# Small products woven between TensorE's large ones, five row slots, bias copies earlier, second norms later on ScalarE

## The edit

The row slots become five, slot = chunk number modulo 5, and the unit rows use the last four of them. The counts of a chunk (`hot`) get two buffers. TensorE's order in a turn changes: each large product is followed by half of a small one; the logits of a chunk move into the next turn (those of the last two chunks stay), the ranks to the end of the turn. ScalarE makes the second norms after the first half's scaling and the copy of hT. The bias copies are issued before the load of chunk 4 instead of after those of chunks 10 and 11. The rows of the last two chunks are placed after the unit table; the last four chunks' scatters have semaphores of their own, and GpSimd tells SyncE in one counter how many have landed.

```diff
--- before.py
+++ after.py
...
     PART = CHUNKS - 4
+
+    RING = 5
     assert CHUNKS % UA == 0 and E == 8 and NU <= P and 16 * NROWS < 1 << 24
...
-        row = sb("row", [P, 4, G, ROW])
+        row = sb("row", [P, RING, G, ROW])
...
-        assert GR * BLK == 4 * G
-        got = row[:].rearrange("p r (s j) k -> p (r s) j k", j=BLK)
+
+        assert GR * BLK == 4 * G and (PART - 1) % RING == 1 and GR == 4 * AHEAD
+        got = row[:, 1:5].rearrange("p r (s j) k -> p (r s) j k", j=BLK)
...
             load_x(chunk_of(3))
             for k in range(4, E):
                 load_w(k)
+            biases(0, E)
 
             load_x(chunk_of(4))
             for k in range(4):
                 store_lo(k)
+            with nc.allow_non_contiguous_dma(reason="biases, once"):
+                sp.dma_start(b_dram[:, :, FC], b2).then_inc(s_bias, 16)
...
             load_x(chunk_of(9))
             for k in range(4, E):
                 store_hi(k)
-            load_x(chunk_of(10))
-            biases(0, E // 2)
-            load_x(chunk_of(11))
-            biases(E // 2, E)
-            with nc.allow_non_contiguous_dma(reason="biases, once"):
-                sp.dma_start(b_dram[:, :, FC], b2).then_inc(s_bias, 16)
-            for k in range(12, CHUNKS):
+            for k in range(10, CHUNKS):
                 load_x(chunk_of(k))
...
-                least = entries(2 * PASSES + 1, 0, EARLY, 16 * G * CHUNKS // 4, 16 * G * PART // 4)
+                least = entries(2 * PASSES + 1, 0, EARLY, CHUNKS - PART + 1, 1)
+                for i in range(4):
+                    sp.wait_ge(s_row[i], 16 * G * PART // 4)
 
                 def ready(k):
-                    if k % AHEAD == 0:
-                        sp.wait_ge(s_row[k // AHEAD], 16 * G * CHUNKS // 4)
-                    for i in range(k // AHEAD + 1, 4):
-                        sp.wait_ge(s_row[i], least[k] & 1023)
+                    if k == AHEAD:
+                        sp.wait_ge(s_land, 2)
+                    sp.wait_ge(s_land, least[k] & 7)
...
                     wait_turn(pool, s_rw, 1, t, 1)
-                    r = t.slot(4)
+                    r = t.index % RING
+                    landing = s_row[t.index % 4] if t.index < PART else s_late[t.index - PART]
                     for b in range(G):
                         pool.indirect_dma_start(out=rows, out_offset=bass.IndirectOffsetOnAxis(ap=slot_low[:, r, b:b + 1], axis=0),
                                                 in_=row[:, r, b, :], in_offset=None, bounds_check=NROWS - 1,
-                                                oob_is_err=False).then_inc(s_row[r], 16)
+                                                oob_is_err=False).then_inc(landing, 16)
...
@@ -621,9 +626,13 @@
                 split_lo(k)
 
             pool.sem_inc(s_landed, 1)
+            pool.sem_inc(s_land, 1)
             pool.wait_ge(s_blank, 16 * 2 * (E - 1))
-            for k in range(CHUNKS):
+            for k in range(CHUNKS + 1):
                 scatter_rows(Turn(k // UA, k % UA, UA, CHUNKS))
+                if k > PART:
+                    pool.wait_ge(s_late[k - 1 - PART], 16 * G)
+                    pool.sem_inc(s_land, 1)
...
             def turn(t):
                 norm1(t.back(1), t)
-                norm2(t.back(4), t)
                 times_in(t.back(2), [0])
                 copy_t(t.back(1), s_ht_ps, s_ht, hT, s_gate)
+                norm2(t.back(4), t)
                 times_in(t.back(2), [1])
                 row_weights(t.back(5))
...
                 if t.real:
                     wait_turn(dve, s_rank, 1, t, 1)
-                    return own(dve.tensor_tensor(ranked[:], ps_rank, hot[:, :, 1:G + 1], ALU.mult))
...
+                    dve.tensor_tensor(ranked[:], ps_rank, hot[:, t.slot(2), :, 1:G + 1], ALU.mult).then_inc(s_rread, 1)
...
+
+                if pl.index < CHUNKS - 2:
+                    place_ranks(pl)
                 if one.real:
                     wait_slot(dve, s_x, 16, one, 16)
                     for b in range(0, G // 2, 2):
-                        sums(0, one, xs, b)
-                place_rows(pl, ranks)
+                        sums(0, xs[:, one.slot(4)], b)
+                if pl.index < CHUNKS - 2:
+                    place_rows(pl)
                 if two.real:
-                    if two.index == 2:
+                    if two.index == 3:
 
                         dve.wait_ge(s_wlo_out, 16 * 4)
-                    wait_slot(dve, s_row, 16 * G, two, 0)
+                    left = two.index - RING
+                    if left >= 0:
+                        dve.wait_ge(s_row[left % 4], 16 * G * (left // 4 + 1))
                     wait_turn(dve, s_tout, 2, two, 2)
-                    dve.scalar_tensor_tensor(out=row[:, two.slot(4), :, P:2 * P], in0=t_sum[:], scalar=0.0,
+                    dve.scalar_tensor_tensor(out=row[:, two.index % RING, :, P:2 * P], in0=t_sum[:], scalar=0.0,
                                              in1=xs[:, two.slot(4)], op0=ALU.max, op1=ALU.add).then_inc(s_x1, 1)
...
                 if rt_.real:
                     wait_turn(dve, s_logit, 1, rt_, 1)
+                    if rt_.index == CHUNKS - 1:
+
+                        dve.wait_ge(s_rank, CHUNKS - 1)
                     dve.tensor_tensor(logit[:], ps_logit, bg_s[:].unsqueeze(1).to_broadcast([P, G, E]), ALU.add).then_inc(s_lsum, 1)
...
-                    wait_turn(dve, s_rank, 1, rt_, 0)
-                    dve.tensor_copy(hot[:, :, 0:1], count[:, :, G:G + 1])
+                    dve.tensor_copy(hot[:, rt_.slot(2), :, 0:1], count[:, :, G:G + 1])
...
                     own.sync(hotted)
+
+                    wait_turn(dve, s_rank, 1, rt_, 0)
                     dve.tensor_tensor_scan(count[:].rearrange("p c g -> p (c g)"), keep[:].rearrange("p c g -> p (c g)"),
-                                           hot[:].rearrange("p c g -> p (c g)"), 0.0, ALU.mult, ALU.add).then_inc(s_hot, 1)
+                                           hot[:, rt_.slot(2)].rearrange("p c g -> p (c g)"), 0.0, ALU.mult, ALU.add).then_inc(s_hot, 1)
...
             dve.tensor_copy(table[:], ps_table).then_inc(s_tab, 1)
-            final = Turn((CHUNKS - 1) // UA, (CHUNKS - 1) % UA, UA, CHUNKS)
-            ranks = place_ranks(final)
-            place_rows(final, ranks)
+            last = [Turn(k // UA, k % UA, UA, CHUNKS) for k in (CHUNKS - 2, CHUNKS - 1)]
+            place_ranks(last[0])
+            place_rows(last[0])
...
+            place_ranks(last[1])
+            place_rows(last[1])
...
-                    for k in halves:
-                        rhs = hs[:, t.slot(2), 4 * k:4 * k + 4, :]
+            def product(t, k, out):
+
+                if t.real:
+                    dst, w = (ps_out, adj_out) if out else (ps_in, adj_in)
+                    if not out:
+                        wait_turn(pe, s_h, 2, t, 2)
+                        if t.index == 0:
+                            pe.wait_ge(s_adj, 5)
                         wait_turn(pe, s_tin, 2, t, k - 1)
                         wait_turn(pe, s_tout, 2, t, k - 1)
-                        for dst, w, e in ((ps_in, adj_in, 0), (ps_out, adj_out, 1)):
-                            pe.matmul(dst[:, k], w[:], rhs, start=True, stop=False)
-                            pe.matmul(dst[:, k], ident_r[:], eb_hi[:, e], start=False, stop=False)
-                            last = pe.matmul(dst[:, k], ident_r[:], eb_lo[:, e], start=False, stop=True)
+                    pe.matmul(dst[:, k], w[:], hs[:, t.slot(2), 4 * k:4 * k + 4, :], start=True, stop=False)
+                    pe.matmul(dst[:, k], ident_r[:], eb_hi[:, out], start=False, stop=False)
+                    last = pe.matmul(dst[:, k], ident_r[:], eb_lo[:, out], start=False, stop=True)
+                    if out:
                         last.then_inc(s_prod, 1)
...
+            def gates(t, k):
+                if t.real:
+                    if k == 0:
+                        if t.index == 0:
+                            pe.wait_ge(s_small, 16 * 9)
+
+                        wait_turn(pe, s_sig, 1, t, 0)
+                    wait_turn(pe, s_ht, 2, t, 1 + k)
+                    for b in range(4 * k, 4 * k + 4):
+                        last = pe.matmul(ps_gate[:, b, 0:3], hT[:, b, :], gate_w[:], start=True, stop=True)
+                    if k:
+                        last.then_inc(s_gate, 1)
+
+            def logits(t, k):
+                if t.real:
+                    if k == 0:
+
+                        wait_turn(pe, s_lsum, 1, t, 0)
+                        wait_turn(pe, s_rread, 1, t.back(t.index - ranked_by(t)), 0)
+                    wait_turn(pe, s_h2t, 2, t, 1 + k)
+                    for b in range(4 * k, 4 * k + 4):
+                        last = pe.matmul(ps_logit[:, b, :], h2T[:, b, :], wg_s[:], start=True, stop=True)
+                    if k:
+                        last.then_inc(s_logit, 1)
...
+            LATE = CHUNKS - 2
...
```

(125 more changed lines are left out.)

## The computation

```python
# graph layer on h = layernorm(x)
h_in  = einsum('mn,bnd->bmd', origin * adj, h)
h_out = einsum('mn,bnd->bmd', origin.T * adj, h)
msg_in  = (h_in  + edge_bias)     * sigmoid(h @ gate_weight + bias_gate)
msg_out = (h_out + out_edge_bias) * sigmoid(h @ out_gate_weight + out_bias_gate)
x = x + relu(msg_in + msg_out + h * sigmoid(h @ loop_gate))

# experts on xf = layernorm(x).reshape(-1, 128); Wg [128, 8], W1 [8, 128, 512], W2 [8, 512, 128]
gate_logits = xf @ Wg + bg
top_w, top_i = top_k(gate_logits, 2);  top_w = softmax(top_w)
for e in range(8):
    h = gelu(xf @ W1[e] + b1[e], approximate=False)
    out = out + w_dense[:, e:e + 1] * (h @ W2[e] + b2[e])
x = x + out
```

## The kernel as it stood

| | us |
|---|---|
| median of 3 executions | 771.78 (770.12 to 773.82) |
| profiled execution, its own time | 766.18 |
| span of the profiled execution | 764.4 |
| TensorE (PE) busy | 685.9 (90%) |
| VectorE (DVE) busy | 625.5 (82%) |
| ScalarE (ACT) busy | 515.0 (67%) |
| GpSimd (POOL) busy | 504.8 (66%) |
| first stage, up to the first unit's product | about 279 |

### Profiler output for the unedited kernel

How to read it: one execution, slowest core, us unless ns; L and a number is a source line. 1 busy time by engine, 2 the same in 40 slices (tenths; PEclk the granted TensorE clock), 3 DMA queues, 4 the chain that set the end, 5 groups by cost and what they waited for, 6 DMA issues and landing times.

```text
span 764.4 us, 18892 instructions
## 1 busy us (share of the span) xinstructions
PE 685.9 (90%) x5004; PEld 623.1 (82%) x5004; DVE 625.5 (82%) x2129; ACT 515.0 (67%) x1389; POOL 504.8 (66%) x460
## 2 busy tenths in 40 slices
PE   3879998989996559999999999999999999999990
PEld 2556676667673459999998999999999999999990
DVE  6889986899889548887887888887888888888880
ACT  3888887677884327666676677776677777777760
POOL 1534656355656765655778578886888888888883
PEclk9998876797986559999999999999999999999995
DMA  9465869652622266669857766459664543544310
GB/s 269 139 196 154 306 248 109 76 138 100 227 80 82 102 196 179 189 198 301 239 163 255 253 182 184 142 175 360 213 171 113 152 116 111 139 125 126 85 41 17
DMA packets 100336, 127.07 MB, mean 166 GB/s; under 512 B 37367, under 2 KB 61824, under 8 KB 100240
## 3 DMA queue, kind: packets, MB, share of 16 engines
q1 hardware_dynamic: 81600, 83.41, 39.3%
q0 software_dynamic: 17344, 42.51, 17.0%
q10 hardware_dynamic: 1296, 0.14, 0.1%
HBM read 71.41 MB, written 56.99 MB: 168 GB/s over the span
## 4 chain that ended last, share of the span: by engine, by line
PE 44%; DMA 4%; issue 1%; POOL 1%; SPq 1%; POOLq 0%; DVE 0%
PE bank L1262 7%; PE bank L1264 7%; PE bank L1263 6%; PE bank L1276 6%; PE bank L1277 6%; PE bank L1281 6%; DMA w_t<-w_split 4%; PE bank L1290 3%; PE bank L1252 3%; POOL out_dram L645 1%; SPq L482 0%; POOLq L151 0%; SPq L494 0%; SPq L466 0%; DVE row L1137 0%
## 5 line engine op out<-in xcount | busy, mean ns | idle before, releaser
L767 ACT ACTIVATE act_f<-bank,b_t 128x256 f32<-128x256 f32 x560 | 220.2, 476 | 42.2 <-PE bank L1264 40.4
L648 POOL DMA_INDIRECT rows<-row,to_row x140 | 165.1, 1179 | 75.5 <-DVE row L1137 44.4
L645 POOL DMA_INDIRECT out_dram<-row,to_row x140 | 183.3, 1309 | 47.4 <-issue 36.9
L610 POOL DMA_INDIRECT rows<-row,slot_low x128 | 130.2, 1017 | 91.0 <-DVE row L833 56.0
L1125 DVE TENSOR_TENSOR act_lo<-act_f,act_hi 128x1024 fp32r<-128x1024 f32 x140 | 170.3, 1217 | 0.1
L1262 PE MATMUL bank<-in_hi,w_t 128*128 128x256 f32 x560 | 158.7, 283 | 3.3 <-DMA w_t<-w_split 2.9
L1264 PE MATMUL bank<-in_hi,w_t 128*128 128x256 f32 x560 | 157.7, 282 | 0.0
L1263 PE MATMUL bank<-in_lo,w_t 128*128 128x256 f32 x560 | 157.2, 281 | 0.0
L1276 PE MATMUL bank<-act_hi,w_t 128*128 128x256 f32 x560 | 149.6, 301 | 1.6 <-DMA w_t<-w_split 1.1
L1277 PE MATMUL bank<-act_hi,w_t 128*128 128x256 f32 x560 | 137.5, 280 | 0.0
L775 ACT ACTIVATE y_t<-bank,b_t 128x256 f32<-128x256 f32 x140 | 66.7, 476 | 99.5 <-PE bank L1281 99.5
(11 more groups left out here) (173 smaller groups left out, 1228.5 us busy)
## 6 DMA issues: line engine op xcount, KB each, us to landing
row<-rows SPq DMA_DIRECT2D x140, 260.0 KB, 3.1
w_t<-w_split SPq DMA_DIRECT2D x40, 512.0 KB, 7.4
xs<-in_x_dram SPq DMA_DIRECT2D x16, 512.0 KB, 4.2
rows<-ends_rep SPq DMA_DIRECT2D x14, 260.0 KB, 5.6
b_t<-biases SPq DMA_DIRECT2D x140, 2.5 KB
rows<-row,to_row POOLq DMA_INDIRECT x140
out_dram<-row,to_row POOLq DMA_INDIRECT x140
row<-in_L_ffn_W_dram SPq DMA_DIRECT2D x4, 512.0 KB, 8.3
```

Source lines behind the costliest of these rows:

```text
L610: pool.indirect_dma_start(out=rows, out_offset=bass.IndirectOffsetOnAxis(ap=slot_low[:, r, b:b + 1], axis=0), in_=row[:, r, b, :], in_offs ...
L645: pool.indirect_dma_start(out=out_rows, out_offset=at, in_=got[:, g, j, P:2 * P], in_offset=None, bounds_check=TOKENS - 1, oob_is_err=Fals ...
L648: pool.indirect_dma_start(out=rows, out_offset=at, in_=got[:, g, j, :], in_offset=None, bounds_check=NROWS - 1, oob_is_err=False).then_inc ...
L767: last = act.activation(act_f[:, s, c, :], ps_h[s][:, c, :], ACT.Gelu, bias=b_t[:, w, c:c + 1])
```

## Expected

VectorE was taken to pace the routing stage's turns, with TensorE the next bound. 14 us gained in front, less about 1 us each for late scatters and early biases, gave 12 to 14 us: 771.8 to about 759 us, range 751 to 768.

## Timing with the edit

Change in run time: -1.1%.

The changed kernel takes 761.24 us (median of 10 executions, 758.44 to 764.44) against 770.31 us for the kernel before in the same comparison (10 executions, 764.09 to 773.82): a ratio of 0.9886, 95% interval 0.9854 to 0.9917, 1.1% faster. The profiled execution of after took 762.17 us with a span of 760.4 us. The profiled execution of before (766.18 us, span 764.4 us) was one of its quickest, so the two traces differ by 4.0 us only, and the other 5 us of the medians cannot be looked up in them.

What follows compares the result with a forecast made beforehand.

Steps and rivals of the forecast that it cites:

- The waits for the row slots: Routing stage: a fifth slot and moving the bias copies take nearly all 14 us of slot waits off VectorE's path.
- always just late: Routing stage: eight scatters plus landing take 13.9 us, a whole turn, so four slots never empty in time.
- TensorE as the next bound: Routing stage, 60 to 240 us: TensorE busy 168.6 of 180 us, so only 11.4 us can go without better clock.
- small products between large ones: TensorE's turns: the weaving should raise its clock, 0.73 to 0.86, or close its gaps a little.
- hT copied before the second norms: ScalarE's order in a turn: should raise TensorE's clock or close its gaps a little; no separate size given.
- Early bias copies: Start of the routing stage: the copies may hold chunk 4's load, costing 1 us.
- Chunk 14 behind the table: Tail: last rows land at 296 us, not 287, delaying unit 8's load and SyncE's queue; 0 to 2 us lost.

## Review

### Why the prediction was right

The direction and the size held: 759 us with a range of 751 to 768 us was forecast, and 761.24 us was measured. The gain was 9.1 us against 12 to 14 us forecast (the terms of that sum, 14 less 1 less 0 to 2, give 11 to 13). That it came so near is in part luck: the turns gave 19.6 us instead of 14, and start and end took back 15.6 us instead of 1 to 3.

**Main cause.** In the first stage VectorE paces a turn with some 12.4 us of work, and the waits that made a turn 14.15 us long are gone: a turn is 12.52 us, VectorE is busy 119.68 of the 120 us from 80 to 200 us (104.59 before), and the twelve turns from x1 of chunk 3 to x1 of chunk 15 give 19.6 us, nearly all of it VectorE's idle time (20.2 us before, 1.5 after). The fifth row slot is needed for it: with VectorE again waiting for the scatter of the chunk four before, and all else as changed, the kernel took 770.19 us against 770.70 us for the kernel before. But the slot is not enough alone. With the 4-byte bias copies back in the middle of the stage the kernel took 774.43 us, and with ScalarE's second norms first 786.24 us. Taking back any one of these three parts undoes the whole gain, so their shares cannot be added.

**The waits for the row slots, 14 us.** It was said that eight scatters and their landing (13.9 us) fill a turn, that the bias copies make it worse, and that a fifth slot and the move of the copies take nearly all of it. The mechanism was right: no such wait is left. But "always just late" was too strong: before the change 10.7 of the 14.0 us were three waits at 110 to 160 us, around the bias copies, one of them 7.49 us long, and the other four came to 3.3 us. And the term was mis-sized, 14 us for 19.6 us: the rest of VectorE's idle time, which the forecast left standing, went with it. With the four-slot wait back the slot wait itself was 4.6 us, but the turns lost 10.1 us, as VectorE's waits for TensorE and ScalarE grew by 3.4 us beside it. That a late VectorE makes those late who then hold VectorE fits this; it was not tested by itself.

**TensorE as the next bound, at most 11.4 us without a better clock.** It was said that TensorE, busy for 168.6 of 180 us, sets the next bound, and that small products between large ones should raise its clock. This step failed. TensorE's busy time from 60 to 240 us was 155.0 us after, 168.6 before, at a granted clock of 0.94 to 1.00 instead of 0.73 to 0.86, and it never set the turn. Its busy time was no floor, since it shrank with the better clock. The forecast looked to the weaving for that, but the weaving did not lift the bound: with the small products behind the pairs the clock was 0.94 from 80 to 200 us and a turn 12.62 us, and the kernel took 761.74 us. With the products woven and the four-slot wait back the clock was 0.93. So the clock rose with either order, and which part raised it was not tested. The weaving, first in the change's name, is worth nothing measurable in time.

**hT copied before the second norms, to close TensorE's gaps "a little".** Under-sized. The gates read hT, and woven gates stand ahead of a large product, so a late hT makes that product late, then ScalarE's second half, then VectorE. With the old order on ScalarE a turn is 14.26 us. The two edits are a pair. How the old ScalarE order does with unwoven products and five slots was not run.

**Early bias copies, 1 us at the start.** It was said that the copies may hold the load of chunk 4 for 1 us, and nothing else was charged to the start. This step failed: there was no term for what woven gates do there. The start, up to VectorE's write of x1 of chunk 3, lost 9.4 us (81.26 against 71.88 us), for two reasons, each of which hides the other. Woven gates make the second half of a product about 1 us late in the first of these turns (ScalarE takes it up at 28.70 us, before the change at 27.46 us), and that moves four additions of VectorE into GpSimd's subtraction of the weights (4.20 us instead of 1.14 us) and lets TensorE's clock fall to half, after which VectorE waits 4.61 us. Without the weaving the first x1 came at 31.9 us instead of 35.9, but chunk 4's load, behind the copies, was waited for 8.91 us, and x1 of chunk 3 was no earlier (81.06 us). With the copies late and the gates woven it came at 82.81 us, with both undone at 73.88 us. Each of these is one trace, and the same start varied by 3.8 us between two traces, but the last one stands clear of that, and the kernel's time agrees: gates put behind the large products in the first five turns took 6.3 us off the kernel with late copies (774.43 to 768.16 us).

The Trainium skill, page "SBUF — State Buffer", section "SBUF: two separate sides", says that VectorE and GpSimd share a port pair as an exclusive lock, held for the whole instruction, and that a VectorE operation with two SBUF inputs needs it against a GpSimd operation that reads SBUF. The additions read hs and t_sum, both in SBUF, and the trace agrees: 4.20 us beside the subtraction, 1.14 us where they began ahead of it.

**Chunk 14 behind the table, 0 to 2 us.** It was said that the last rows land at 296 us on the old clock, that unit 8's rows and SyncE's queue behind them wait for that, and that TensorE needs unit 6's weights, which come behind it, near 300 us. The chain was right, with GpSimd idle for 9.08 us at its head, but the size was off: the units took 5.2 us longer. SyncE was held one unit earlier, at unit 7's rows, so that TensorE ran out before unit 5, at 287.4 us, which is 296.7 us on the old clock (the units began 9.2 us sooner). And SyncE went on at 290.1 us, 299.4 us on the old clock, not 296: the scatters, reckoned at 1.28 us each, came up to 2.06 us apart once the units had begun. TensorE waited 3.46 us, and behind that its clock was 0.50 for some 5 us, worth up to 2.5 us more, which the forecast left out. With chunk 14 placed before the table the wait was gone, the kernel took 756.69 us, and the units 483.9 us instead of 490.1.

**What stays open.** The two traces differ by 4.0 us and the medians by 9.1. And why the copies in the middle cost 13 us is only partly shown: a late load of x is 3.4 us of it. Stops of 2.0 to 3.6 us of VectorE, TensorE and ScalarE between 131 and 141 us, two of them together, have no releaser in the trace and fall within the copies' time. The Trainium skill, page "Runtime: NRT & Kernel Launch", section "Instruction fetch mechanics", says that each sequencer fetches its next instructions by a DMA queue of its own. By that, fetches stuck behind thousands of 4-byte copies would look like this; no run here shows it.

### What to carry to other kernels

When the pacing engine waits for a buffer whose refill time (13.9 us here) just matches the turn (14.15 us), one more buffer can be worth more than the named wait: 10.1 us for 4.6 us here. A small product put ahead of a large one makes the large one wait for the small one's inputs: weave only where those are early, and compare the first turns with plain ones. Copies of 4-byte elements belong where no load that is needed soon stands behind them, and work moved behind a table "to clear the path" must be checked against the queue that it feeds.

### What the runs showed of the hardware

- Nine copies of 4-byte elements (5,120 elements, 20 KB) stand at 115 to 145 us before the change, and the DMA engines were busy for 0.90 of that time, against 0.47 without them. At the start, in the trace with unwoven products, the DMA share was at most 0.28 from 26 to 46 us and yet a load of 512 KB, issued behind eight of them at 35.4 us, was waited for until 52.6 us (8.91 us of VectorE): a low share did not mean a free path. Moving the copies out of the middle was worth 13 us of 774.
- TensorE's granted clock in the turns went from 0.80 (80 to 200 us, before) to 1.00 with woven small products, to 0.94 with unwoven ones and to 0.93 with woven ones and the four-slot wait. Its busy time fell from 112.60 to 106.66, 111.18 and 107.26 us of the 120. After the wait of 3.46 us it was 0.50 until about 296 us.
- Four VectorE additions with both inputs in SBUF took 3.1 us longer beside GpSimd's subtraction (4.20 and 4.21 us instead of 1.14).
